# A separable convolution and a spiral recurrence: the pointwise matmuls of a tile woven between its hidden-layer matmuls

## The chip, the cores and the metric

One core of one Trainium2 chip runs the whole program. The metric is the device time in microseconds of one execution. The kernel before takes 4501.62 us, the median of three runs (4475.35 to 4502.8).

## What is computed

Two layers follow each other on `x` of shape (32, 56, 56, 256), float32.

```python
# layer 0
h = relu(x)
h = depthwise_conv_3x3(h, dw_kernel, dilation 2) + dw_bias
h = h @ pw_kernel + pw_bias                      # 256 -> 256
x = h * inv + (beta - moving_mean * inv)
# layer 1, over the 3136 pixels in spiral order, one after another
u = concat(g[ci], mean of the neighbours of ci)  # 512 values
y = tanh(u @ w1 + b1) @ w2 + b2
g[ci] = g[ci] + y * w_y
```

## The kernel before, in words

The program has two stages. The second (from about 3000 us) walks the spiral as a wavefront and is not touched by the change. The first handles 112 image rows (56 rows for each of two halves of 16 images) as 784 tiles of 128 pixels, 7 tiles a row. For each tile TensorE computes two products from the same convolved pixels:

- `hid`, 128x512, the pixels (and the sums of their neighbours) times the merged weights. Each factor is split into a high and a low part, so each of four blocks `k` of 128 input channels takes three matmuls: high pixels by `w_hi` (L863), high pixels by `w_lo` (L864), low pixels by `w_hi` (L865). That makes 12 matmuls of 512 columns.
- `point`, 128x256, the layer-0 output of these pixels, from the first two blocks only: L869, L870 and L871, 6 matmuls of 256 columns.

`hid` lies in PSUM banks 4 and 5, `point` in banks 6 and 7, both by turns of the tile number. A `point` bank is not started by TensorE: ScalarE first copies the bias into it (L556, semaphore `xp_filled`), and the matmuls add to it. Each matmul carries its own weight load (the pixels are the stationary side).

The order of the work on each engine is written out by a loop over ticks, one tile a tick. In the numbering used here, ticks are counted modulo 14 (two rows).

On TensorE a tick is: the seven transposes of a new input half-row (L845), in 4 of 14 ticks; then, for its tile `n`, waits on `lo_ready` (the split pixels, from VectorE), `xp_filled` at `n + 1` and `hid_copied` at `n - 1`; then the 12 + 6 matmuls.

On ScalarE a tick handles the tile that TensorE had one tick earlier: wait for `hid_ready`, copy `hid` to `ex` (L506), wait for `xp_ready`, copy `point` to `ex` (L508). Then come, in some ticks, a cast of pixels to their high part `u_hi` (L526, ticks 0, 3, 4, 5, 7, 10, 11, 12), the centre tap of the convolution (L536, ticks 8 and 10), and the ReLU of an input half-row (L547, ticks 2, 5, 9, 12). Last comes the bias copy into the `point` bank just emptied (L556), which frees it for the tile two later. So ticks 5 and 12 hold a cast and a ReLU ahead of the bias copy, and tick 10 a cast and a centre tap. By the bounds of the loops, casts and ReLUs fall together in 105 ticks, and a cast and a centre tap in 53.

VectorE does the other eight taps (L662), the neighbour sums (L675, L688) and the low parts `u_lo` (L712), each after its cast. It works about six ticks ahead of TensorE. GpSimd stores `ex` by an indirect DMA (L453). SyncE loads the input rows.

Of the kernel before, what the change touches and what calls it, by code (L numbers as in the profile page):

```python
# [8 lines left out]
P = 128  # L9
CK = C // P  # L10
# [6 lines left out]
T = W // WI  # L17
# [233 lines left out]
def build(nc, x, dwk, dwb, pwk, pwb, gamma, beta, mmean, mvar, w1, b1, w2, b2, wy,  # L251
# [7 lines left out]
    with ctx:  # L259
# [211 lines left out]
        @block.scalar  # L471
        def _(act):
            bc = lambda a, n: a.partition_broadcast(P)
            loads = [
                (mva, bc(mvar, C)), (gam, bc(gamma, C)),
                (pw, pwk.rearrange("a b (k p) n -> p (a b k) n", p=P)),
                (pwb_r, bc(pwb, C)), (mme, bc(mmean, C)), (bet, bc(beta, C)), (wy_s, bc(wy, C)),
                (w1a, w1[0:C, :].rearrange("(k p) n -> p k n", p=P)),
                (w1b, w1[C:2 * C, :].rearrange("(k p) n -> p k n", p=P)),
                (b1_r, bc(b1, HID)), (b2_col[:, :], bc(b2, 1)), (wave_idx[:, :], wave_row), (sel_sb[:, :], sel),  # L480
            ]
            for dst, src in loads:
                act.dma_start(dst, src).then_inc(wts_in, 16)
            act.wait_ge(taps_in, 48)

            for tick in range(FIRST_TICK, LAST_TICK + 1):
                if tick == SQRT_TICK:
                    act.wait_ge(setup_v, 1)
                    act.activation(t1, t0, ACT.Sqrt).then_inc(setup_a, 1)
                if tick == ROUND_TICK:  # L490

                    act.wait_ge(setup_pe, 2)
                    for k in range(CK):
                        act.activation(w_hi[:, k, :], psum[:, 6 + k, :], ACT.Copy).then_inc(setup_a, 1)
                    for k in range(CK):
                        act.activation(w_hi[:, CK + k, :], psum[:, 4 + k, :], ACT.Copy, scale=0.25).then_inc(setup_a, 1)
                if tick == FILL_TICK:
                    act.wait_ge(setup_v, SETUP_V)
                    for n in range(XP_BANKS):
                        act.activation(xp_bank(n), bias_all[:, :], ACT.Copy).then_inc(xp_filled, 1)  # L500
                n = tick - ROW_AT - TILE_LAG - 1
                if 0 <= n < TILES1:
                    act.wait_ge(hid_ready, n + 1)
                    if n >= OUT1_SLOTS:
                        act.wait_ge(stored[n % OUT1_SLOTS], 16 * (n // OUT1_SLOTS))
                    act.activation(ex[:, n % OUT1_SLOTS, 0:HID], psum[:, 4 + n % 2, :], ACT.Copy).then_inc(hid_copied, 1)  # L506
                    act.wait_ge(xp_ready, n + 1)
                    act.activation(ex[:, n % OUT1_SLOTS, HID:HID + C], xp_bank(n), ACT.Copy).then_inc(xp_copied, 1)  # L508

                R, n = row_at_tick(tick)  # L510
                if R is not None and n in (0, 3, 4, 5):
                    part, second = divmod((0, None, None, 1, 2, 3)[n], 2)
                    a, size = part_cols(part)
                    slot = (2 * R + part) % U_SLOTS
                    if second:
                        act.wait_ge(near_step, NEAR_DONE[R])
                        src = near_sum(R)[:, :, a:a + size]
                    else:
                        act.wait_ge(conv_step, conv_done_for(R // 2))
                        src = dw_rows[:, R % D_SLOTS, :, NB + a:NB + a + size]  # L520

                        back = 2 * R + part - U_SLOTS
                        if back >= 0:
                            act.wait_ge(xp_ready, back // 2 * T + (T if back % 2 else PART_TILES[0]))
                            act.wait_ge(lo_ready, 2 * back + 2)
                    act.activation(u_hi[:, slot, CK * second:CK * second + CK, 0:size], src,  # L526
                                   ACT.Copy).then_inc(hi_ready, 1)

                k, n = divmod(tick + 6, 2 * T)
                if n in (0, 2) and 0 <= k < PAIRS:  # L530
                    c = n // 2
                    act.wait_ge(row_ready, 2 * CK * (k + 1))
                    if k >= 3 and c == 0:

                        act.wait_ge(lo_ready, 4 * 2 * (k - 2))
                    act.activation(pair_rows(dw_rows, k, c, NB), pair_rows(relu_rows, k, c, PADX * NB),  # L536
                                   ACT.Identity, bias=dwb_c[:, c:c + 1],
                                   scale=taps[:, c, 4:5]).then_inc(centre_ready, 1)

                r, n = divmod(tick + 19, T)  # L540
                if n in (0, 3) and 0 <= r < ROWS:
                    c = n // 3
                    act.wait_ge(x_transposed, CK * r + c + 1)
                    if r >= R_SLOTS and r % 2 == 0 and c == 0:

                        act.wait_ge(conv_step, top_taps_done(r // 2 - 2))
                    act.activation(relu_rows[:, r % R_SLOTS, c, PADX * NB:PADX * NB + COLS].rearrange(  # L547
                                       "p (w t b) -> p t b w", t=T, b=NB),
                                   x_ps[:, c, 0:COLS].rearrange("p (t b w) -> p t b w", b=NB, w=WI),
                                   ACT.Relu).then_inc(row_ready, 1)  # L550

                n = tick - ROW_AT - TILE_LAG - 1
                if 0 <= n < TILES1 - XP_BANKS:

                    act.wait_ge(xp_copied, n + 1)
                    act.activation(xp_bank(n), bias_all[:, :], ACT.Copy).then_inc(xp_filled, 1)  # L556


            act.wait_ge(xp_ready, TILES1)
            for i in range(V_ROWS):  # L560
                last = act.activation(v_sel[:, i, :], v_rows[:, :], ACT.Copy, scale=sel_sb[:, i:i + 1])
            last.then_inc(v_ready, 1)
            for c in range(TILES):
                act.wait_ge(pre_ready, c + 1)
                act.activation(psum[:, c % BANKS, :], psum[:, c % BANKS, :], ACT.Tanh).then_inc(th_ready, 1)  # L565
                ahead = c + AHEAD
                if ahead < TILES and by_act(ahead):
                    act.wait_ge(px_in[ahead % PX_SLOTS], 16 * HALVES * (ahead // PX_SLOTS + 1))
                    act.wait_ge(y_ready, ahead - BANKS + 1)
                    act.activation(psum[:, ahead % BANKS, :], pre_t[:, ahead % PX_SLOTS, :],  # L570
                                   ACT.Copy).then_inc(copied, 1)
                for part, level in HIGH_ROWS_AT.get(c, ()):
                    act.wait_ge(s_turned, S_COUNT[part, level])
                    act.activation(s_rows[0:BIAS_AT, part, :], psum[0:BIAS_AT, BANKS + part, 0:P],  # L574
                                   ACT.Copy).then_inc(s_ready, 1)

        @block.vector
        def _(dve):
# [137 lines left out]

            dve.wait_ge(lo_ready, 4 * ROWS)
            dve.memset(pre_t, 0.0).then_inc(pre_clear, 1)
            dve.wait_ge(xp_ready, TILES1)

            dve.memset(s_rows.bitcast(f32), 1.0).then_inc(rows_set, 1)
            dve.wait_ge(rows_set, 1)
# [75 lines left out]
        def _(pe):  # L798
# [31 lines left out]
            for tick in range(FIRST_TICK, LAST_TICK + 1):  # L830
# [19 lines left out]
                if 0 <= n < TILES1:  # L850
# [6 lines left out]
                    if n >= 2:  # L857
                        pe.wait_ge(hid_copied, n - 1)
                    hid, point = psum[:, 4 + n % 2, :], xp_bank(n)

                    for k in range(2 * CK):
                        hi, lo = u_hi[:, slot, k, at:at + P], u_lo[:, slot, k, at:at + P]
                        pe.matmul(hid, hi, w_hi[:, k, :], start=k == 0, stop=False)  # L863
                        pe.matmul(hid, hi, w_lo[:, k, :], start=False, stop=False)  # L864
                        last = pe.matmul(hid, lo, w_hi[:, k, :], start=False, stop=k == 2 * CK - 1)  # L865
                    last.then_inc(hid_ready, 1)
                    for k in range(CK):
                        hi, lo = u_hi[:, slot, k, at:at + P], u_lo[:, slot, k, at:at + P]
                        pe.matmul(point, hi, pw_hi[:, k, :], start=False, stop=False, skip_group_check=True)  # L869
                        pe.matmul(point, hi, pw_lo[:, k, :], start=False, stop=False, skip_group_check=True)  # L870
                        last = pe.matmul(point, lo, pw_hi[:, k, :], start=False, stop=k == CK - 1,  # L871
                                         skip_group_check=True)
                    last.then_inc(xp_ready, 1)


            pe.wait_ge(hid_copied, TILES1)
# [118 lines left out]
```

## Time and profile before

| | |
|---|---|
| median of 3 runs | 4501.62 us |
| the profiled execution, device time | 4502.8 us |
| its span | 4501.0 us |
| TensorE busy, share of the span | 4313.7 us, 96% |
| VectorE busy | 3970.0 us, 88% |
| ScalarE busy | 2614.1 us, 58% |
| TensorE's granted clock over the span | 0.99 |

A matmul's busy time in this profile reaches over the start of the next one, since matmuls are pipelined. What a matmul costs is therefore read from the distance between the start of one and the start of the next. Idle time in brackets behind a row is that of the engine just before the instruction, with what ended it.

### The profile page before, as it was taken

The numbers are of one execution on the slowest core, as the hardware profiler recorded it, in microseconds if no ns is written. First come the engines' busy times: TensorE is split into PE (matmuls) and PEld (weight loads), VectorE is DVE, ScalarE is ACT, GpSimd is POOL, SyncE is SP. The second block draws the span as 40 slices with busy tenths as digits, with TensorE's granted clock in tenths as the row PEclk, the third lists the DMA queues.
The fourth block names the chain that finished last, engine by engine and source line by source line (L and its number), as shares of the span: only waits on it lengthen the run. The fifth ranks groups of instructions, "written<-read, shape, count | busy, mean of one in ns | idle before, by whom it ended". The sixth has DMA issues, their size and how long they took to land. (4 is left out here: it accounts for less than half of the span.)

```text
span 4501.0 us, 62820 instructions
## 1 busy us (share of the span) xinstructions
PE 4313.7 (96%) x21177; PEld 3334.6 (74%) x21177; DVE 3970.0 (88%) x5682; ACT 2614.1 (58%) x4523; POOL 2103.3 (47%) x1694
## 2 busy tenths in 40 slices
PE   3999999999999999999999999989999999999889
PEld 2888888888888888888888888864455555555566
DVE  7999999999998899999999999738899989998874
ACT  3666666666666666666666666544444444444551
POOL 0644434444444334333433443436676766765542
PEclk6999999999999999999999999999999999999999
DMA  4444444444444444444444443459999999998751
GB/s 98 138 144 144 142 146 143 140 148 138 142 147 141 141 149 139 144 144 142 144 144 139 149 139 134 160 187 331 336 347 350 331 312 298 307 286 245 212 167 37
DMA packets 257007, 835.52 MB, mean 186 GB/s; under 512 B 64304, under 2 KB 65584, under 8 KB 256560
## 3 DMA queue, kind: packets, MB, share of 16 engines
q1 hardware_dynamic: 148656, 417.52, 33.0%
q0 software_dynamic: 105776, 411.21, 24.7%
q8 instruction: 172, 2.82, 0.3%
q10 hardware_dynamic: 2256, 2.77, 0.2%
q14 instruction: 147, 1.20, 0.1%
HBM read 420.17 MB, written 425.85 MB: 188 GB/s over the span
## 5 line engine op out<-in xcount | busy, mean ns | idle before, releaser
L453 POOL DMA_INDIRECT s_px<-ex,wave_idx x784 | 1186.7, 1514 | 1804.1 <-ACT ex L508 1753.6
L662 DVE SCALAR_TENSOR_TENSOR dw_rows<-relu_rows,taps,dw_rows 128x1792 f32<-128x1792 f32 x872 | 1800.1, 2075 | 6.0 <-ACT relu_rows L547 5.0
L863 PE MATMUL psum<-w_hi,u_hi 128*128 128x512 f32 x3136 | 1256.0, 401 | 35.0 <-DVE u_lo L712 33.5
L864 PE MATMUL psum<-w_lo,u_hi 128*128 128x512 f32 x3136 | 1227.5, 391 | 0.0
L865 PE MATMUL psum<-w_hi,u_lo 128*128 128x512 f32 x3136 | 1223.7, 390 | 0.0
L465 POOL DMA_INDIRECT out<-x_tok x897 | 912.7, 1018 | 588.3 <-DVE x_tok L744 386.2
L506 ACT ACTIVATE ex<-psum 128x512 f32<-128x512 f32 x784 | 468.7, 598 | 903.3 <-PE psum L865 899.6
L883 PE MATMUL psum<-dw_rows,ident 128*128 128x512 f32 x1666 | 880.1, 610 | 44.3 <-DMA dw_rows<-s_px 28.9
L736 DVE CUSTOM_DVE_ANT_0 psum<-psum,x_tok,b_col 128x512 f32<-128x512 f32 x897 | 677.0, 755 | 154.6 <-ACT psum L565 153.9
L565 ACT ACTIVATE psum<-psum 128x512 f32<-128x512 f32 x897 | 522.0, 582 | 488.8 <-PE psum L894 485.7
L863 PEld LDWEIGHTS psum<-w_hi,u_hi 128*128 128x128 f32 x3136 | 591.4, 189 | 135.7 <-DVE u_lo L712 33.7
L865 PEld LDWEIGHTS psum<-w_hi,u_lo 128*128 128x128 f32 x3136 | 589.2, 188 | 131.8
L864 PEld LDWEIGHTS psum<-w_lo,u_hi 128*128 128x128 f32 x3136 | 592.4, 189 | 95.7
L894 PE MATMUL psum<-u_hi 128*128 128x512 f32 x897 | 619.5, 691 | 43.6 <-ACT u_hi L574 42.8
L883 PEld LDWEIGHTS psum<-dw_rows,ident 128*128 128x128 f32 x1666 | 275.4, 189 | 263.1 <-DMA dw_rows<-s_px 126.7
L744 DVE SCALAR_TENSOR_TENSOR x_tok<-x_tok,near,dw_rows 128x256 f32<-128x256 f32 x897 | 433.0, 483 | 26.5 <-DMA out<-x_tok 22.1
L870 PE MATMUL psum<-pw_lo,u_hi 128*128 128x256 f32 x1568 | 443.4, 283 | 0.0
L871 PE MATMUL psum<-pw_hi,u_lo 128*128 128x256 f32 x1568 | 443.4, 283 | 0.0
L869 PE MATMUL psum<-pw_hi,u_hi 128*128 128x256 f32 x1568 | 439.5, 280 | 0.0
L712 DVE TENSOR_TENSOR u_lo<-near,u_hi 128x1024 fp32r<-128x1024 f32 x224 | 243.7, 1088 | 209.9 <-ACT u_hi L526 209.9
L547 ACT ACTIVATE relu_rows<-psum 128x896 f32<-128x896 f32 x224 | 413.2, 1848 | 21.5 <-DMA dwb_c<-L_conv_dw_bias 10.7
L508 ACT ACTIVATE ex<-psum 128x256 f32<-128x256 f32 x784 | 301.0, 384 | 70.7
(95 smaller groups left out, 4828.4 us busy)
## 6 DMA issues: line engine op xcount, KB each, us to landing
dw_rows<-s_px SPq DMA_DIRECT2D x1230, 192.0 KB
x_tok<-x SPq DMA_DIRECT2D x112, 896.0 KB, 6.9
dw_rows<-s_px SPq DMA_DIRECT2D x338, 144.0 KB
out<-x_tok POOLq DMA_INDIRECT x897
s_px<-ex,wave_idx POOLq DMA_INDIRECT x784, 3.9
dw_rows<-s_px SPq DMA_DIRECT2D x112, 96.0 KB
dw_rows<-s_px SPq DMA_DIRECT2D x114, 48.0 KB
relu_rows<-coef SPq DMA_DIRECT2D x1, 5212.0 KB, 18.4
```

Source lines behind the costliest of these rows:

```text
L453: pool.indirect_dma_start(s_px[n // (H * T)], bass.IndirectOffsetOnAxis(wave_idx[:, n:n + 1], 0), ex[:, n % OUT1_SLOTS, :], None, bounds_c ...
L465: pool.indirect_dma_start(out_rows, bass.IndirectOffsetOnAxis(store_idx[:, c:c + 1], 0), o_t[:, c % OUT_SLOTS, :], None, bounds_check=OUT_ ...
L506: act.activation(ex[:, n % OUT1_SLOTS, 0:HID], psum[:, 4 + n % 2, :], ACT.Copy).then_inc(hid_copied, 1)
L565: act.activation(psum[:, c % BANKS, :], psum[:, c % BANKS, :], ACT.Tanh).then_inc(th_ready, 1)
L662: dve.scalar_tensor_tensor(out=dst, in0=pair_rows(relu_rows, k + ky - 1, c, 2 * kx * NB), scalar=taps[:, c, 3 * ky + kx:3 * ky + kx + 1], ...
L736: dve.tensor_tensor_reduce(out=bank, in0=bank, in1=w2_row, scale=1.0, scalar=b2_col[:, 0:1], op0=ALU.mult, op1=ALU.add, accum_out=y_of(c)) ...
L863: pe.matmul(hid, hi, w_hi[:, k, :], start=k == 0, stop=False)
L864: pe.matmul(hid, hi, w_lo[:, k, :], start=False, stop=False)
L865: last = pe.matmul(hid, lo, w_hi[:, k, :], start=False, stop=k == 2 * CK - 1)
L870: pe.matmul(point, hi, pw_lo[:, k, :], start=False, stop=False, skip_group_check=True)
L883: pe.matmul(psum[:, c % BANKS, :], ident[:, :], pre_t[:, c % PX_SLOTS, :], start=True, stop=False)
L894: pe.matmul(psum[:, c % BANKS, :], s_rows[:, part, :], v_sel[:, row, :], start=False, stop=True, skip_group_check=by_act(c)).then_inc(pre_ ...
```

## The change

The six `point` matmuls are issued between the twelve `hid` matmuls: in the first two blocks `k`, each 512-column matmul is followed by the 256-column one with the same pixels. The semaphore `xp_ready` is now given by the sixth `point` matmul, the twelfth in the tile, and `hid_ready` by the last matmul of the tile. Three waits elsewhere that used `xp_ready` as the sign that a tile's pixels are used up now use `hid_ready`.

```diff
-                            act.wait_ge(xp_ready, back // 2 * T + (T if back % 2 else PART_TILES[0]))
+                            act.wait_ge(hid_ready, back // 2 * T + (T if back % 2 else PART_TILES[0]))
...
-            act.wait_ge(xp_ready, TILES1)
+            act.wait_ge(hid_ready, TILES1)
...
-            dve.wait_ge(xp_ready, TILES1)
+            dve.wait_ge(hid_ready, TILES1)
...
                     for k in range(2 * CK):
+
                         hi, lo = u_hi[:, slot, k, at:at + P], u_lo[:, slot, k, at:at + P]
                         pe.matmul(hid, hi, w_hi[:, k, :], start=k == 0, stop=False)
+                        if k < CK:
+                            pe.matmul(point, hi, pw_hi[:, k, :], start=False, stop=False, skip_group_check=True)
                         pe.matmul(hid, hi, w_lo[:, k, :], start=False, stop=False)
+                        if k < CK:
+                            pe.matmul(point, hi, pw_lo[:, k, :], start=False, stop=False, skip_group_check=True)
                         last = pe.matmul(hid, lo, w_hi[:, k, :], start=False, stop=k == 2 * CK - 1)
+                        if k < CK:
+                            last_point = pe.matmul(point, lo, pw_hi[:, k, :], start=False, stop=k == CK - 1,
+                                                   skip_group_check=True)
+                    last_point.then_inc(xp_ready, 1)
                     last.then_inc(hid_ready, 1)
-                    for k in range(CK):
-                        hi, lo = u_hi[:, slot, k, at:at + P], u_lo[:, slot, k, at:at + P]
-                        pe.matmul(point, hi, pw_hi[:, k, :], start=False, stop=False, skip_group_check=True)
-                        pe.matmul(point, hi, pw_lo[:, k, :], start=False, stop=False, skip_group_check=True)
-                        last = pe.matmul(point, lo, pw_hi[:, k, :], start=False, stop=k == CK - 1,
-                                         skip_group_check=True)
-                    last.then_inc(xp_ready, 1)
```

On TensorE, the start of a tile reads before (names are of the tiles in memory: `w_` is the hidden layer's weight, `pw_` the pointwise one, `u_` the pixels):

```order
L863 MATMUL psum<-w_hi,u_hi 128x512 [waits hid_copied,xp_filled,lo_ready]
L864 MATMUL psum<-w_lo,u_hi 128x512
L865 MATMUL psum<-w_hi,u_lo 128x512
L863 MATMUL psum<-w_hi,u_hi 128x512
L864 MATMUL psum<-w_lo,u_hi 128x512
```

and now:

```order
L863 MATMUL psum<-w_hi,u_hi 128x512 [waits hid_copied,xp_filled,lo_ready]
L865 MATMUL psum<-pw_hi,u_hi 128x256
L866 MATMUL psum<-w_lo,u_hi 128x512
L868 MATMUL psum<-pw_lo,u_hi 128x256
L869 MATMUL psum<-w_hi,u_lo 128x512
L871 MATMUL psum<-pw_hi,u_lo 128x256
```

The 256-column matmuls have moved in between, and the first matmul's waits are the same. The end of a tile, up to the transposes of the next tick, reads before:

```order
L865 MATMUL psum<-w_hi,u_lo 128x512
L869 MATMUL psum<-pw_hi,u_hi 128x256
L870 MATMUL psum<-pw_lo,u_hi 128x256
L871 MATMUL psum<-pw_hi,u_lo 128x256
L869 MATMUL psum<-pw_hi,u_hi 128x256
L870 MATMUL psum<-pw_lo,u_hi 128x256
L871 MATMUL psum<-pw_hi,u_lo 128x256
L845 MATMUL psum<-ident,x_tok 128x128 [waits row_ready,x_in0]
```

and now:

```order
L871 MATMUL psum<-pw_hi,u_lo 128x256
L863 MATMUL psum<-w_hi,u_hi 128x512
L866 MATMUL psum<-w_lo,u_hi 128x512
L869 MATMUL psum<-w_hi,u_lo 128x512
L863 MATMUL psum<-w_hi,u_hi 128x512
L866 MATMUL psum<-w_lo,u_hi 128x512
L869 MATMUL psum<-w_hi,u_lo 128x512
L845 MATMUL psum<-ident,x_tok 128x128 [waits row_ready,x_in0]
```

The matmul that gives `hid_ready` stood six places from the end of the tile and is now the last; the one that gives `xp_ready` was the last and now has six behind it. The order on ScalarE, VectorE and SyncE is the same as before.

## Rows read from the trace of the kernel before

**Rows 1.** Busy time by stretch: columns are us, PE, PEld, DVE, ACT, POOL, PEclk, DMA share, GB/s
```profile
500.00:1000.00 500.00, 500.00 (x2714) 432.97 (x2713) 469.12 (x292) 335.97 (x542) 215.42 (x136) 1.00 0.44 142
```
**Rows 2.** The page's costliest groups
```profile
L863 PE MATMUL psum<-w_hi,u_hi 128*128 128x512 f32 x3136 | 1256.0, 401 | 35.0 <-DVE u_lo L712 33.5
L506 ACT ACTIVATE ex<-psum 128x512 f32<-128x512 f32 x784 | 468.7, 598 | 903.3 <-PE psum L865 899.6
```
**Rows 3.** TensorE in order of time, around one tile: start us, us, engine, line
```profile
1006.96 0.39 PE L865 MATMUL psum<-w_hi,u_lo 128*128 128x512 f32 x1
1007.19 0.28 PE L869 MATMUL psum<-pw_hi,u_hi 128*128 128x256 f32 x1
1007.30 0.28 PE L870 MATMUL psum<-pw_lo,u_hi 128*128 128x256 f32 x1
1007.42 0.28 PE L871 MATMUL psum<-pw_hi,u_lo 128*128 128x256 f32 x1
...
1007.90 0.40 PE L863 MATMUL psum<-w_hi,u_hi 128*128 128x512 f32 x1
1008.13 0.40 PE L864 MATMUL psum<-w_lo,u_hi 128*128 128x512 f32 x1
1008.37 0.39 PE L865 MATMUL psum<-w_hi,u_lo 128*128 128x512 f32 x1
...
1010.65 0.28 PE L869 MATMUL psum<-pw_hi,u_hi 128*128 128x256 f32 x1
...
1011.36 0.44 PE L863 MATMUL psum<-w_hi,u_hi 128*128 128x512 f32 x1
1011.64 0.39 PE L864 MATMUL psum<-w_lo,u_hi 128*128 128x512 f32 x1
```
**Rows 4.** ScalarE in order of time, ticks 5 and 6
```profile
1007.39 0.60 ACT L506 ACTIVATE ex<-psum 128x512 f32<-128x512 f32 x1 [2.12 <-PE psum L865]
1008.10 0.38 ACT L508 ACTIVATE ex<-psum 128x256 f32<-128x256 f32 x1
1008.38 0.84 ACT L526 ACTIVATE u_hi<-near 128x768 fp32r<-128x768 f32 x1
1009.12 1.85 ACT L547 ACTIVATE relu_rows<-psum 128x896 f32<-128x896 f32 x1
1010.77 0.47 ACT L556 ACTIVATE psum<-bias_all 128x256 f32<-128x256 f32 x1
1011.18 0.57 ACT L506 ACTIVATE ex<-psum 128x512 f32<-128x512 f32 x1
1011.66 0.36 ACT L508 ACTIVATE ex<-psum 128x256 f32<-128x256 f32 x1
```
**Rows 5.** ScalarE in tick 10, first and last instruction
```profile
1025.53 0.60 ACT L506 ACTIVATE ex<-psum 128x512 f32<-128x512 f32 x1 [0.34 <-PE psum L865]
...
1029.24 0.39 ACT L556 ACTIVATE psum<-bias_all 128x256 f32<-128x256 f32 x1
```
**Rows 6.** TensorE in ticks 10 and 11
```profile
1026.04 0.40 PE L863 MATMUL psum<-w_hi,u_hi 128*128 128x512 f32 x1
...
1029.50 0.93 PE L845 MATMUL psum<-ident,x_tok 128*128 128x128 f32 x7
1030.18 0.48 PE L863 MATMUL psum<-w_hi,u_hi 128*128 128x512 f32 x1
```
**Rows 7.** ScalarE in tick 9, a tick with a ReLU and no cast
```profile
1022.07 0.60 ACT L506 ACTIVATE ex<-psum 128x512 f32<-128x512 f32 x1 [1.09 <-PE psum L865]
...
1024.69 0.50 ACT L556 ACTIVATE psum<-bias_all 128x256 f32<-128x256 f32 x1
```
**Rows 8.** VectorE: the low part that waits for the cast of tick 10
```profile
1027.61 1.23 DVE L712 TENSOR_TENSOR u_lo<-near,u_hi 128x1024 fp32r<-128x1024 f32 x1 [1.57 <-ACT u_hi L526]
```
**Rows 9.** TensorE: the first matmul that uses that low part, seven tiles after 1011.36
```profile
1037.19 0.45 PE L863 MATMUL psum<-w_hi,u_hi 128*128 128x512 f32 x1
1037.48 0.40 PE L864 MATMUL psum<-w_lo,u_hi 128*128 128x512 f32 x1
```

## The prediction

> **What bounds the kernel now.** I read the busy time by stretch first. In the first stage TensorE is busy in every microsecond (500.00 of 500) at a granted clock of 1.00, and VectorE in 469 of 500 [rows 1]. The matmuls of a tile are issued without a hole, so this stage lasts as long as TensorE's starts are apart. The costliest groups agree: ahead of the 3136 L863 matmuls TensorE idled 35.0 us in all, while ScalarE idled 903.3 us ahead of its `hid` copies, waiting for TensorE's L865 [rows 2]. Taken as an average ScalarE has room. But its room is not the same in every tick, and that is what the change acts on.
>
> Next, TensorE in order of time [rows 3]. The tile from 1007.90 to 1011.36 takes 3.46 us: twelve 512-column matmuls in 2.75 us (to 1010.65), 0.229 each, and six 256-column ones in 0.71 us, 0.118 each. The distance between starts goes by a matmul's own size; that is the price that I use.
>
> The tile after it shows the one thing that does not fit: its first matmul is 0.28 us from the next (1011.36 to 1011.64) where the tile before has 0.23 (1007.90 to 1008.13). ScalarE in order of time says why [rows 4]. In tick 5 it starts the `hid` copy at 1007.39, then does the `point` copy, a cast and a ReLU, and only then the bias copy, 1010.77 to 1011.24, which TensorE needs for the tile at 1011.36. The matmul is shown from 1011.36 but held back about 0.05 us. A bias copy that ends 0.12 us ahead of a tile's start is thus already 0.05 us late; to be free of the wait it must end some 0.17 us ahead. The same stands seven tiles later, 0.29 us from 1037.19 to 1037.48 [rows 9], so it is the pattern of every tick 5 and 12. The slack of this chain is below zero in one tile of seven, before the change touches it.
>
> **The change part by part.** *The matmuls themselves.* Eighteen remain, with the same sizes and operands, each with its weight load. At 0.229 and 0.118 the tile stays at 3.46 us. What the trace does not show is the alternation: now five more 256-column matmuls a tile stand right behind a 512-column one, and five more 512-column ones right behind a 256-column one. Two rows bound it. The first 256 behind a 512 is 0.11 from the next (1007.19 to 1007.30), the following one 0.12 [rows 3]: 0.01 less on five a tile gives 784 x 0.05 = 39 us less. The early 512s behind the 256s are 0.23 and 0.24 apart (1007.90, 1008.13, 1008.37), while 1006.96 to 1007.19 is 0.23 [rows 3]: at most 0.01 more on five a tile, 39 us more. The rows pull in opposite directions by equal amounts, so I take zero and keep both ends, -39 and +39.
>
> *The two semaphores.* ScalarE's order is unchanged: it waits for `hid_ready`, copies `hid`, then waits for `xp_ready`. Before, the last `hid` matmul started at 1006.96 and the copy at 1007.39, 0.43 later [rows 3, 4]. The `point` matmuls ran beside that copy, and the `point` copy began at 1008.10. Now the last `hid` matmul is the last of the tile and starts 0.23 before the tile's end at 1007.90, at 1007.67; the `hid` copy starts 0.43 later, at 1008.10. `xp_ready` has long been given, but nothing can use it, since its copy is queued behind the `hid` copy. When neither copy has to wait, they are 0.48 apart (1011.18 to 1011.66) [rows 4]. So the `point` copy starts at 1008.58 instead of 1008.10, and everything behind it in the tick is 0.48 us later. The `hid` copy used to lie beside the `point` matmuls; that cover is gone.
>
> *Ticks 5 and 12.* The bias copy now ends at 1011.24 + 0.48 = 1011.72. With the 0.17 above TensorE starts at 1011.89, against a tile start of 1011.36: a hold of 0.53, of which 0.05 was there. Nothing behind it on TensorE can go ahead, so each such tick costs 0.48 us. With the 105 ticks of the loops' bounds this is 50.4 us. ScalarE waited 2.12 us at the start of the tick [rows 4], so the late tick before doesn't add to it, and the held tile gives its own `hid_ready` later, so the debt is not carried on.
>
> *Tick 10.* The bias copy ends at 1029.24 + 0.39 = 1029.63, would now end at 1030.11, and with 0.17 frees the matmul at 1030.28; the tile starts at 1030.18 behind its transposes [rows 5, 6]. That is 0.10 late. The first matmul behind transposes is shown at 0.48 long instead of 0.40 [rows 6], so part of it may be hidden; I take 0.05, with bounds of 0 and 0.10: 53 x 0.05 = 2.7 us (0 to 5).
>
> *The other ticks.* The fullest of them is the one with a ReLU alone. Its bias copy ends at 1024.69 + 0.50 = 1025.19, would end at 1025.67, and its tile starts at 1026.04 [rows 6, 7]: 0.37 left against 0.17 needed. It costs nothing; were that room gone, each 0.1 us over it would cost 10 us, since about as many ticks hold a ReLU alone as hold one with a cast (105 x 0.1).
>
> *VectorE.* Its low part waits for a cast (1.57 us idle) and ends at 1027.61 + 1.23 = 1028.84; TensorE uses it from 1037.19 [rows 8, 9]. A cast 0.48 us later eats 0.48 of 8.35 us. It is nothing, and since TensorE's row of seven tiles gets longer VectorE gains room.
>
> *The three moved waits.* For reuse of the pixel slots the last reader of a tile is now the `hid` matmul, and each waited-for tile is one that ScalarE has already waited for in the same or an earlier tick. Nothing. At the end of the stage the last `point` copy is 0.5 us later, once.
>
> *The sum.* 50.4 + 2.7 + 0 = 53 us on the profiled execution's 4502.8 us, which gives 4556. That execution stands 1.2 us above the median of the three runs, so I say 4555.
>
> The Trainium skill ("TensorE: Matmul & The Clock Gate", Back-to-back issue gap) gives the distance of warm matmuls as N / 2.4 + 2.5 ns, which would be 216 and 109 ns here; an estimate by that page makes the tile 3.25 us. The rows show 0.229 and 0.118, so in this kernel something adds about 10 ns to each matmul, and whether the alternation touches that is the second rival.
>
> **The rivals.**
>
> *Alternation costs.* Each 512 behind a 256 pays the 0.01 of the bound above, and the holds remain: 4555 + 39 = 4594. For it speaks 0.24 at 1008.13; against it, that five of six are as short as the others within the trace's hundredth.
>
> *Alternation pays.* If a matmul that follows one into another bank, of another size, is 0.01 shorter, as the first 256 is, then the twelve alternating matmuls save 0.12 a tile. In the held ticks TensorE gains nothing, since ScalarE's chain sets the start there: 784 x 0.12 - 105 x 0.12 = 81 us, less 53: 28 us faster, 4474. It decides from 53 / (679 x 12) = 0.0065 us a matmul. Against it: the last 512 before a 256 is 0.23 to the next, no less than its neighbours [rows 3].
>
> *The hold does not appear* (the change doesn't do to ScalarE what I say). If the 0.05 of today is something else and the bias copy has 0.5 us of unseen room, the order of equal matmuls makes no difference: 4502, within 1%. Against it: the bias copy ends 0.12 before the one matmul that is late.
>
> *VectorE is late too.* If the low parts have less room at some rows than in rows 8 and 9, one more hold of 0.48 a row comes on top: 112 x 0.48 = 54, 4609.
>
> **How the numbers follow.** Forecast 0.66, alternation costs 0.12, alternation pays 0.10, no hold 0.08, VectorE late 0.04. The forecast's own range, with a third to two thirds of the alternation's bounds and 0.40 to 0.53 a hold, is 4528 to 4582. The range of 8 in 10 reaches a little to both sides: 4505 to 4588. A measurement of this kernel can tell about 1% from no change, which is 45 us. Slower by more than that, over 4547: 0.46 of the forecast's 0.66, and the two slower rivals, together 0.62. Faster by more: the tail of the second rival, 0.04. Within 1%: 0.34.
>
> **What would show it.** Right: the tile without transposes is still 3.46 us from first start to first start in six ticks of seven; the first matmul of the tile behind ticks 5 and 12 is about 0.75 us from the second (0.23 + 0.53); ScalarE's `hid` copy starts 0.2 us behind the next tile's first matmul, and the `point` copy 0.48 behind it; the stage is some 53 us longer and the second stage the same. Wrong: a 256-column matmul that is 0.11 or 0.13 from its successor throughout, a hold in other ticks (ReLU alone, or behind transposes by more than 0.1), or waits of TensorE on `u_lo`.

## The result

The changed kernel takes 4561.99 us (median of 6 runs, 4555.22 to 4574.22) against 4494.52 us (6 runs, 4475.35 to 4502.8) for the kernel before. The two medians stand 67.5 us apart. The ratio, estimated over the single runs and not from the two medians, is 1.0158, with a 95% interval of 1.0136 to 1.0182: slower, on the side forecast and inside the range. Between the two profiled executions (4565.45 and 4502.8 us) the difference is 62.7 us, where the prediction added 53.

The busy time by stretch of the changed kernel, which answers to [rows 1] (same columns), no longer shows TensorE busy all the time:

```profile
500.00:1000.00 500.00, 494.53 (x2654) 418.04 (x2653) 458.30 (x285) 317.83 (x531) 211.42 (x133) 1.00 0.42 140
```

In the same 500 us TensorE issues 2654 matmuls where it issued 2714, 2.2% fewer, at the same granted clock of 1.00. It shows idle time (5.5 us), but that is about half of the loss of 2.2% (11 us), because a matmul's bar reaches over the next start (0.39 us shown for 0.23 from start to start) and covers the first 0.16 us or so of a gap.

The page's groups that answer to [rows 2]:

```profile
L863 PE MATMUL psum<-w_hi,u_hi 128*128 128x512 f32 x3136 | 1260.7, 402 | 66.2 <-DVE u_lo L712 47.9
L506 ACT ACTIVATE ex<-psum 128x512 f32<-128x512 f32 x784 | 470.3, 600 | 1106.5 <-PE psum L869 1099.1
```

ScalarE now waits 1106.5 us ahead of its `hid` copies (903.3 before). It waits more and yet is what holds TensorE up: it waits in eleven ticks of fourteen, and its bias copy comes too late in two.

TensorE in order of time around a held tile, which answers to [rows 3] (L869 is now a 512-column matmul, the last of a tile):

```profile
1029.05 0.39 PE L869 MATMUL psum<-w_hi,u_lo 128*128 128x512 f32 x1
1029.73 0.47 PE L863 MATMUL psum<-w_hi,u_hi 128*128 128x512 f32 x1 [0.29 <-issue]
1030.04 0.28 PE L865 MATMUL psum<-pw_hi,u_hi 128*128 128x256 f32 x1
```

Between the last matmul of one tile and the first of the next there is 0.68 us instead of 0.23, and from the first to the second 0.31 instead of 0.23: 0.45 + 0.08 = 0.53 us of hold, the figure of the prediction. ScalarE in the tick 5 ahead of it, which answers to [rows 4]:

```profile
1026.00 0.60 ACT L506 ACTIVATE ex<-psum 128x512 f32<-128x512 f32 x1 [2.34 <-PE psum L869]
1026.49 0.38 ACT L508 ACTIVATE ex<-psum 128x256 f32<-128x256 f32 x1
1026.75 0.85 ACT L526 ACTIVATE u_hi<-near 128x768 fp32r<-128x768 f32 x1
1027.49 1.86 ACT L547 ACTIVATE relu_rows<-psum 128x896 f32<-128x896 f32 x1
1029.11 0.52 ACT L556 ACTIVATE psum<-bias_all 128x256 f32<-128x256 f32 x1
```

The tile that follows the copied one began at this row of TensorE:

```profile
1025.80 0.39 PE L863 MATMUL psum<-w_hi,u_hi 128*128 128x512 f32 x1
```

The `hid` copy starts 0.20 us behind it and the `point` copy 0.49 later; the bias copy ends at 1029.63, when the next tile could have begun at 1029.05 + 0.23 = 1029.28.

A plain tile, one with neither a hold nor transposes beside it, now takes 3.48 us from first start to first start, where it took 3.46:

```profile
1014.61 0.39 PE L863 MATMUL psum<-w_hi,u_hi 128*128 128x512 f32 x1
...
1015.30 0.40 PE L869 MATMUL psum<-w_hi,u_lo 128*128 128x512 f32 x1
1015.54 0.28 PE L871 MATMUL psum<-pw_hi,u_lo 128*128 128x256 f32 x1
...
1018.09 0.39 PE L863 MATMUL psum<-w_hi,u_hi 128*128 128x512 f32 x1
```

The list of waits between 200 and 2900 us counts the places where TensorE stood idle ahead of a first matmul (columns: total us, times, longest us):

```profile
PE psum L863 <- issue: 15.8, 54, 0.5
PE psum L863 <- DVE u_lo L712: 14.4, 49, 0.3
```

That is 103 holds, 102 of them behind ticks 5 and 12, and half of them are put down to VectorE. The prediction had named waits on `u_lo` as a sign of being wrong. The profile infers the releaser, and here it names the wrong one. The first matmul waits for three signs, and the hold at 1003.36 us is put down to `u_lo`; yet VectorE's two low parts of this tile (the first two rows of the second fence) ended at 989.60 and 994.97. The one that ended just ahead of the hold, at 1003.19, is 768 wide and belongs to the last three tiles of the row:

```profile
1002.68 0.39 PE L869 MATMUL psum<-w_hi,u_lo 128*128 128x512 f32 x1
1003.36 0.47 PE L863 MATMUL psum<-w_hi,u_hi 128*128 128x512 f32 x1 [0.29 <-DVE u_lo L712]
```

```profile
988.39 1.21 DVE L712 TENSOR_TENSOR u_lo<-dw_rows,u_hi 128x1024 fp32r<-128x1024 f32 x1
...
993.75 1.22 DVE L712 TENSOR_TENSOR u_lo<-near,u_hi 128x1024 fp32r<-128x1024 f32 x1 [2.15 <-ACT u_hi L526]
...
1002.24 0.95 DVE L712 TENSOR_TENSOR u_lo<-near,u_hi 128x768 fp32r<-128x768 f32 x1
```

```profile
1002.74 0.52 ACT L556 ACTIVATE psum<-bias_all 128x256 f32<-128x256 f32 x1
```

The bias copy ended at 1003.26, 0.10 us ahead of the held start, as in the rows above (1029.63 and 1029.73). In this trace it is so for all 105 tiles behind a cast and a ReLU: each starts 0.099 to 0.101 us after its bias copy ends, and 3.7 us or more after its own low parts. The bias copy has no row among the releasers here, and an experiment that moved nothing else (second below) made all of these rows vanish.

### The profile page after: what moved, and what is told of

Same layout as the page of the kernel before. It is cut to its first block and busy times, and to the rows that moved or that the text cites. A ratio compares the mean times of both kernels' runs of the same rounds, so it can differ in the third digit from the quotient of the medians.

```text
span 4563.7 us, 62820 instructions
## 1 busy us (share of the span) xinstructions
PE 4344.0 (95%) x21177; PEld 3308.3 (72%) x21177; DVE 3968.7 (87%) x5682; ACT 2544.3 (56%) x4523; POOL 2129.4 (47%) x1694
## 5 line engine op out<-in xcount | busy, mean ns | idle before, releaser
L453 POOL DMA_INDIRECT s_px<-ex,wave_idx x784 | 1214.6, 1549 | 1837.4 <-ACT ex L508 1775.7
L863 PE MATMUL psum<-w_hi,u_hi 128*128 128x512 f32 x3136 | 1260.7, 402 | 66.2 <-DVE u_lo L712 47.9
L869 PE MATMUL psum<-w_hi,u_lo 128*128 128x512 f32 x3136 | 1239.3, 395 | 0.0
L506 ACT ACTIVATE ex<-psum 128x512 f32<-128x512 f32 x784 | 470.3, 600 | 1106.5 <-PE psum L869 1099.1
L863 PEld LDWEIGHTS psum<-w_hi,u_hi 128*128 128x128 f32 x3136 | 589.2, 188 | 233.9 <-DVE u_lo L712 102.4
L869 PEld LDWEIGHTS psum<-w_hi,u_lo 128*128 128x128 f32 x3136 | 588.6, 188 | 135.3
L556 ACT ACTIVATE psum<-bias_all 128x256 f32<-128x256 f32 x782 | 332.9, 426 | 5.7
```

What stands on the lines that cost most here:

```text
L453: pool.indirect_dma_start(s_px[n // (H * T)], bass.IndirectOffsetOnAxis(wave_idx[:, n:n + 1], 0), ex[:, n % OUT1_SLOTS, :], None, bounds_c ...
```

## The experiments

Each kernel was timed in turns with the kernel before. The end of the first stage is also read from one execution of each, as the start of the last L863-type matmul (the first matmul of a block): it leaves out the second stage, whose own differences of some us blur the totals. Before the change it stands at 2989.6 us, and behind it at 3051.0, 61.4 us later, so nearly all of the 62.7 us is in the first stage:

```profile
L863 PE MATMUL psum<-w_hi,u_hi x3136: 387/395/794, 105.9 to 2989.6; 128*128 128x512 f32 x196
```

```profile
L863 PE MATMUL psum<-w_hi,u_hi x3136: 387/395/792, 104.4 to 3051.0; 128*128 128x512 f32 x196
```

This mark is good to about 2 us. The first tile starts up to 2 us earlier or later from one execution to the next, and where the `point` matmuls do not come last, the marked matmul is up to 0.7 us nearer to the end of its tile. Taken from the first tile's start to the last tile's, the changed kernel is 62.2 us longer than before instead of 61.4, and the differences below move by up to 1.6 us.

**The late sign alone.** The matmul order of before, with one wait more on ScalarE:

```diff
+                    act.wait_ge(xp_ready, n + 1)
                     act.wait_ge(hid_ready, n + 1)
```

> The matmul order of the kernel before, but ScalarE's copy of hid also waits for the sign of the tile's last matmul. Theory (the late copy holds the bias copy, which holds the tile after ticks 5 and 12): all of the holds, 105 x 0.48 = 50 us over before, first matmul of those tiles some 0.5 us late, plain tiles still 3.46 us. Rival (the alternation itself costs the time): no change from before, within 5 us.

Measured: ratio 1.0122 (1.0091 to 1.0153), stage end 3042.1, 52.5 us later than before.

```profile
L864 PE MATMUL psum<-w_hi,u_hi x3136: 387/395/796, 104.2 to 3042.1; 128*128 128x512 f32 x196
```

```profile
1026.72 0.28 PE L872 MATMUL psum<-pw_hi,u_lo 128*128 128x256 f32 x1
1027.30 0.47 PE L864 MATMUL psum<-w_hi,u_hi 128*128 128x512 f32 x1 [0.29 <-issue]
1027.60 0.39 PE L865 MATMUL psum<-w_lo,u_hi 128*128 128x512 f32 x1
```

From the last 256 to the first 512 there is 0.58 instead of 0.12, and 0.30 instead of 0.23 after it: the same 0.53 us. One wait, with no matmul moved, reproduces 52.5 of 61.4 us.

**The bias copy early, in the changed kernel.** The bias copy moves on ScalarE from the end of the tick to right behind the `point` copy:

```diff
                     act.activation(ex[:, n % OUT1_SLOTS, HID:HID + C], xp_bank(n), ACT.Copy).then_inc(xp_copied, 1)
+                    if n < TILES1 - XP_BANKS:
+                        act.wait_ge(xp_copied, n + 1)
+                        act.activation(xp_bank(n), bias_all[:, :], ACT.Copy).then_inc(xp_filled, 1)
...
-                n = tick - ROW_AT - TILE_LAG - 1
-                if 0 <= n < TILES1 - XP_BANKS:
-
-                    act.wait_ge(xp_copied, n + 1)
-                    act.activation(xp_bank(n), bias_all[:, :], ACT.Copy).then_inc(xp_filled, 1)
```

> The changed kernel with the bias copy moved on ScalarE to right behind the point copy, ahead of the cast and the ReLU. Theory: no hold left in any tile; what stays is the price of the alternation, about 0.022 us on each plain tile (3.48 to 3.49 for 3.46), 10 to 17 us over before. Rival (alternation costs it all): stays 60 to 70 us over before.

Measured: ratio 0.9994 (0.9972 to 1.0017), stage end 2995.2, 55.8 us earlier than in the changed kernel and 5.6 later than before.

```profile
L860 PE MATMUL psum<-w_hi,u_hi x3136: 389/397/794, 104.0 to 2995.2; 128*128 128x512 f32 x196
```

```profile
500.00:1000.00 500.00, 500.00 (x2708) 428.17 (x2707) 466.90 (x291) 336.75 (x541) 232.24 (x136) 1.00 0.43 142
```

No hold is left, TensorE is busy in all of 500 us again, and the waits on `u_lo` are gone although VectorE's work was not touched. The signs still come as late as in the changed kernel, and ScalarE's casts, which VectorE's low parts wait for, now have the bias copy ahead of them; what was cured is only what stood between the signs and the bias copy.

**Point matmuls first.** Six 256-column matmuls, then twelve of 512, so a tile has the late `hid_ready` but no alternation:

```diff
+                    for k in range(CK):
+                        hi, lo = u_hi[:, slot, k, at:at + P], u_lo[:, slot, k, at:at + P]
+                        pe.matmul(point, hi, pw_hi[:, k, :], start=False, stop=False, skip_group_check=True)
...
+                    last.then_inc(xp_ready, 1)
                     for k in range(2 * CK):
...
```

> The six 256-column matmuls of a tile first, then the twelve of 512: no alternation, but hid_ready still on the tile's last matmul and xp_ready early. Theory: the holds alone, 50 us over before, plain tiles 3.46 us, 10 us or so faster than the changed kernel. Rival (alternation costs it): as before. If the 512-column matmuls behind a run of 256-column ones are the slow ones, the plain tile is 3.46 here as well, since a tile has one such place as before.

Measured: ratio 1.0119 (1.0096 to 1.0143), stage end 3040.3: 50.7 us of holds without alternation.

```profile
L869 PE MATMUL psum<-w_hi,u_hi x3136: 389/389/628, 105.8 to 3040.3; 128*128 128x512 f32 x196
```

**Point matmuls first, and the bias copy early.** Both edits together.

> Point matmuls first, and the bias copy right behind the point copy. Theory: neither holds nor alternation, so at or 5 us below before (the 0.05 us holds of before go too), and 10 to 17 us below the alternating kernel with the early bias copy. Rival (VectorE's later low parts or ScalarE's copies cost something of their own): still tens of us over before.

Measured: ratio 0.9981 (0.9965 to 0.9997), stage end 2981.0, 8.6 us earlier than in the kernel before and 14.2 earlier than in the alternating one with the early bias copy.

```profile
L866 PE MATMUL psum<-w_hi,u_hi x3136: 389/391/628, 106.2 to 2981.0; 128*128 128x512 f32 x196
```

**The bias copy early, in the kernel before.** The edit of the second experiment alone.

> The kernel before with the bias copy moved to right behind the point copy, no other change. Theory: the 0.05 us holds of 105 tiles go, 5 to 9 us below before (the point-first kernel with the early bias copy ended its first stage 8.6 us earlier), and no tile longer than 3.47 us. Rival (the point-first order itself gave those 8.6 us): the same time as before, within 2 us.

Measured: ratio 0.9985 (0.9968 to 1.0003), stage end 2984.3, 5.3 us earlier than before (3.7 from first tile to last), close to 105 times the 0.05 us hold; the tiles behind ticks 5 and 12 are 3.46 us long again. The rest of the 8.6 us of the experiment above (3.3) goes with the point-first order, or is the spread between executions. The total time cannot be told from no change.

```profile
L860 PE MATMUL psum<-w_hi,u_hi x3136: 389/395/796, 104.2 to 2984.3; 128*128 128x512 f32 x196
```

**The two copies in the order of their signs.** The changed kernel, with `xp_ready` and the `point` copy ahead of `hid_ready` and the `hid` copy, and the bias copy left last:

```diff
+                    act.wait_ge(xp_ready, n + 1)
...
+                    act.activation(ex[:, n % OUT1_SLOTS, HID:HID + C], xp_bank(n), ACT.Copy).then_inc(xp_copied, 1)
                     act.wait_ge(hid_ready, n + 1)
...
-                    act.wait_ge(xp_ready, n + 1)
-                    act.activation(ex[:, n % OUT1_SLOTS, HID:HID + C], xp_bank(n), ACT.Copy).then_inc(xp_copied, 1)
```

> The changed kernel with ScalarE's two copies in the order in which their signs now come: point, then hid; the bias copy stays last. Theory: the point copy (0.28 us of ScalarE's chain) is back beside the matmuls, so a hold shrinks from 0.53 to about 0.25 us: 105 x 0.20 = 21 us of holds over before and 10 to 14 us of alternation, 31 to 35 us over before. Rival (the hold comes from the late hid_ready alone, not from the length of ScalarE's chain behind it): unchanged, 60 to 70 us over before.

Measured: ratio 1.0074 (1.0046 to 1.0101), 33 us of 4497.5, stage end 3022.4, 32.8 us later than before. A hold is now 0.24 us on average, where 0.25 was expected. The length of the chain counts, not the lateness of the sign alone.

```profile
L863 PE MATMUL psum<-w_hi,u_hi x3136: 387/397/792, 104.5 to 3022.4; 128*128 128x512 f32 x196
```

**Half of the change.** Three `point` matmuls in between, three at the end behind the sign for `hid` (`if k < 1` in place of `if k < CK`, and the loop of before from block 1).

> Half of the change: the three point matmuls of the first block between the hid ones, the other three at the end of the tile, behind the sign for hid. Theory: hid_ready comes three matmuls (0.35 us) ahead of the tile's end, so the hid copy starts 0.15 us before the end and the point copy 0.33 us after it, where it was 0.20 before: holds grow by 0.13 us, 14 us, and half of the alternation's 10 to 14 us: 20 us over before. Rival (the holds go by the share of matmuls moved): half of 50 and half of 12, 31 us over before.

Measured: ratio 1.0049 (1.003 to 1.0067), 22 us (14 to 30), nearer to the theory's 20 than to 31. The stage ends at 3015.3, 25.7 us later, between the two.

```profile
L863 PE MATMUL psum<-w_hi,u_hi x3136: 387/395/796, 104.8 to 3015.3; 128*128 128x512 f32 x196
```

The times do not decide between the two, but the parts do: on average a held tile starts 0.10 us late and its first matmul is 0.07 us longer to the next, a hold of 0.17 where the theory has 0.13 + 0.05. What I had wrong is the other part: three alternating matmuls cost about as much as six (plain tile 3.48 us for 3.46), so the theory's total came close with one term wrong.

**Why an alternating tile is longer.** Two kernels, both with the early bias copy. In the first, the `point` matmuls write into the `hid` bank (the layer-0 product is left out and `hid` is altered):

```diff
+                    point = psum[:, 4 + n % 2, 0:C]
                     for k in range(2 * CK):
```

> The changed kernel with the early bias copy, with the point matmuls writing into the first 256 columns of the tile's hid bank, so the point product is left out and hid is altered: alternation of size without alternation of bank. If changing the bank is what makes the 512-column matmuls behind the 256-column ones 0.01 us longer, plain tiles are 3.46 us and the time 12 us below the early-bias kernel with two banks, some 5 to 9 us below before. If it is the size, 3.48 to 3.49 us and about as before.

Measured: ratio 1.0007 (0.9988 to 1.0026), stage end 2994.8, plain tiles 3.48 to 3.49, as in the early-bias kernel with two banks. The change of bank is not it.

```profile
L861 PE MATMUL psum<-w_hi,u_hi x3136: 388/397/797, 103.9 to 2994.8; 128*128 128x512 f32 x196
```

In the second each `point` matmul takes the pixels of the other block (`m = (k + 1) % CK` in its operands):

> The alternating order with the early bias copy, but each point matmul takes the pixels of the other block, so no 256-column matmul has the same stationary pixels as its neighbours. If loading the same pixels again is what makes alternating tiles 3.48 to 3.49 us long, plain tiles are 3.46 us and the stage ends some 11 us earlier than in the early-bias alternating kernel; if the change of size is what costs, 3.48 to 3.49 us and as there.

Measured: ratio 1.0019 (1.0 to 1.0038), stage end 2995.4, plain tiles 3.48 to 3.49. The same pixels twice in a row are not it either. Change of size is what all the slow orders share; that it is the cause is left over, not shown, since no kernel alternated between two weights of equal size.

```profile
L861 PE MATMUL psum<-w_hi,u_hi x3136: 387/395/792, 104.2 to 2995.4; 128*128 128x512 f32 x196
```

**The candidate again.**

> The same kernel as e6_point_first_fill_early in more rounds, as the candidate that beats both. Theory: 5 to 9 us below before, with an interval that excludes no change; plain tiles 3.46 us, no holds.

Measured: ratio 0.9992 (0.9976 to 1.0009), stage end 2979.0. The stage does end some 10 us earlier, but in the total, where medians of the same kernel before moved between 4494.5 and 4497.9 us over the groups of runs, this cannot be told from no change, and the interval that was to exclude it does not. I do not claim a faster version.

## Why the prediction held, and where it did not

The likeliest case came true, with its mechanism.

*The hold.* Predicted: ScalarE's `point` copy 0.48 us later, a hold of 0.53 us where 0.05 was, in 105 tiles, 50.4 us. The rows show 0.49 and 0.53, and 103 holds between 200 and 2900 us. The late sign alone costs 52.5 us, point first 50.7, and taking the hold away gives 55.8 back, 5 of which are the old holds. The rival that nothing is held fell with the first experiment, and the one of VectorE being late with the second. Waits on `u_lo` were a poor sign of being wrong: already before the change the profile put 33.5 of the 35.0 us that TensorE idled ahead of L863 down to `u_lo` [rows 2].

*Tick 10.* Predicted at 2.7 us with bounds of 0 and 5; measured at nothing: the first matmul starts 0.68 us after the first of the seven transposes ahead of it and is 0.31 from the next, as before. The 0.17 us of room that the prediction asked for is made of the 0.10 from the bias copy's end to the start and about 0.07 by which a held first matmul is longer to the next; behind transposes that distance is 0.31 with or without a hold, so only the 0.10 counted, and it was just there. The last tick 10 of the stage has no transposes behind it, and the tile that follows is held by 0.70 us (the one place of the 103 that is not behind a tick 5 or 12):

```profile
2895.75 0.40 PE L869 MATMUL psum<-w_hi,u_lo 128*128 128x512 f32 x1
2896.68 0.47 PE L863 MATMUL psum<-w_hi,u_hi 128*128 128x512 f32 x1 [0.53 <-issue]
```

*The alternation.* This is the term that was mis-sized, though inside its bounds, and with it the sign of a plain tile of still 3.46 us failed. I took zero between -39 and +39 us. The changed kernel's stage is 8.9 us longer than with the late sign alone and 10.7 longer than with point first; with the early bias copy the difference is 10.9 to 14.2 us. Of its two bounding rows both were true and one outweighed the other: on average over the tiles between 200 and 2900 us of one execution the 256-column matmuls came down from about 0.119 to 0.1165 us, and the 512-column ones right behind them lie at 0.232 to 0.237, against 0.229 to 0.234 for the second to sixth of a tile before and 0.227 late in a tile. So *alternation costs* was right in sign and three to four times too dear, and *alternation pays* was wrong. The rows that the zero was taken from are printed to 0.01 us, and the whole effect is 0.02 us a tile.

*The sum.* 52.5 of holds and 8.9 of alternation make the 61.4 us of the first stage. The 53 of the prediction lacks the second. That the forecast total of 4555 lies only 7 us from the measured 4561.99 is in part luck: the kernel before came out 7 us faster over six runs (4494.52) than over the three that the forecast started from, and this hid about half of what the added time was short by.

## What to carry to other kernels

An engine that waits a quarter of the span (1106.5 us) can still set the pace in the few ticks in which its work is longest. Before moving a sign, look for the tick where it does most, follow it to the release that the busy engine needs, and compare that with the start of the next tile; a first matmul that is 0.28 us from its successor instead of 0.23 was the whole warning. And in a queue that is worked in order, put what frees a resource right behind what empties it: with the bias copy ahead of the cast and the ReLU, the same late signs held no tile.

## What was not expected of the hardware

In the changed kernel a 512-column matmul right behind a 256-column one was 0.232 to 0.237 us from its successor on average, by place in the tile, against 0.227 late in a run of 512s, while the 256 in between took 0.115 to 0.119 instead of mostly 0.120. The sum of a pair is longer by a few ns whatever the bank and whatever the pixels. Three such pairs in a tile cost about as much as six. Which part of the array or of its loads makes it so stays open. The Trainium skill ("TensorE: Matmul & The Clock Gate", Back-to-back issue gap) gives N / 2.4 + 2.5 ns as the gap of a single warm matmul, an estimate of 216 and 109 ns for the two sizes. Neither order reaches them, and against that rule the alternation moved the 256-column matmuls some ns nearer and the 512-column ones some ns away.
